# Attention and experts in one stage by slots, and one-hots of list entries by a comparison

## The chip, the cores and the metric

The kernel runs on one core of one Trainium2 chip. The metric is device time in microseconds (us) of one execution of the whole program. The kernel before takes 3001.99 us, the median of three runs (3001.71 to 3005.92). The engines are named as in the profile: PE is TensorE (PEld its weight loads), DVE is VectorE, ACT is ScalarE, POOL is GpSimd, SP is SyncE, which here only issues DMAs.

## The reference, cut to what matters

There are 10,000 nodes with 128 features. First a dense pass, then a graph attention that yields four scores a node, then a mixture of four experts of which each node uses two:

```python
y  = layernorm(x)
x1 = x + relu(adj @ (item_feat @ W_item.T + b_item) + y @ W_user.T + b_user)   # adj is 10000 x 10000
y  = layernorm(x1)
h  = (y @ W_gat)                                 # 16 = 4 heads x 4 experts
a_src, a_dst = (h * att_src).sum(-1), (h * att_dst).sum(-1)     # 4 heads each
e  = leaky_relu(a_src[src] + a_dst[dst], 0.2)    # 524288 edges and a loop for each node
ee = exp(e - segment_max(e, dst)[dst])
agg = segment_sum(h[src] * ee / segment_sum(ee, dst)[dst], dst) + b_gat
scores = layernorm(agg).reshape(M, 4, 4).mean(1) # over the heads
g   = softmax of the two largest scores, 0 for the other two experts
out = x1 + sum over experts of g[e] * (gelu(y @ W1[e] + b1[e]) @ W2[e] + b2[e])
```

An index beyond the last node is clamped to it. Only edges whose destination is one of the 10,000 nodes can change the output, and those with the clamped destination are counted in a histogram.

## The kernel before, in words

The nodes are tiled in batches of 512 (NB = 20 batches; the last has 272 rows), a batch in four blocks of 128 (UB = 4). The program is a row of stages; each has a program for every engine and ends on a barrier.

**Stage 1** (to 1957 us) reads the adjacency matrix, turns it on DVE, multiplies it on PE, and writes `x1_rows`, `normed_columns` (y, transposed) and `node_table` (a row of 24 values a node: h, a_src, a_dst) to DRAM. Beside it the edges are sorted into lists, six columns of 128 edges for each block: `source` holds the source node of each list entry, and `edge_lanes` in DRAM the destination's lane (0 to 127) within its block. In the tail of the stage (L980) the lane is masked off `source`. The change keeps this stage but for a few constants and two DVE instructions.

**Stage 2** (1957 to 2653 us) is the attention. A loop (`slots`) runs over the batches, 24 list columns (UT) each:

- POOL (L1156) gathers the 24 columns with 24 indirect DMAs into `gath`; ACT copies them to `held` (L1272), which frees one of the two `gath` buffers for the next gather.
- SP loads the lanes, spread over all partitions, to `lane_bc`; DVE compares them with the partition's number (L1388): `hotT` is a one-hot matrix, lane by entry. ACT turns it to `maskT`, 0 or -2^100 (L1265).
- DVE cuts the 4 gathered a_src values into three bfloat16 parts (`as_cut`); PE turns them in three groups of 8 columns (L1174, one PSUM buffer `turned_ps`), ACT copies the result to `asT` (L1256).
- PE spreads a_src over the lanes: `spread_as`, 32 matmuls of 12x128 by 12x384 (eight groups `tri` of four heads, L1196) into four PSUM buffers `as_rows`. For each, DVE adds the mask and takes the maximum (L1406). The matmul for a buffer waits until the maximum has read it.
- Between the groups, after tri 3, 5 and 7, PE also turns `hotT` to `hot`, entry by lane (`turn_hot`, L1186), and ACT copies it (L1286).
- DVE finishes the segment maximum (the instructions after the maxima, L1411 to L1423, "top" below); PE sends it back to the entries (`spread_am`, L1208, 24 matmuls of 24 columns), and DVE sums the three parts (L1342) and forms the logits, ACT their exponentials (L1250).
- One slot later DVE forms the payload, weight times h and the weight, in three bfloat16 parts (`payload`, L1355 on); PE sums it over the entries by `hot` (`gather_sum`, L1220); DVE adds the parts (`sums`, L1377) into `nd_all`.

DVE's order in slot i is hotT(i), logits(i-1), as_cut(i), payload(i-1), the 32 maxima of i, top(i), sums(i-1).

**Stage 3** (2653 to the end) is the experts. DVE first makes the gates of all 80 blocks at once (`center`, `rank_scores`, `share_gates`, L28 to L74, with one Sqrt and one Exp on ACT). The loop then runs over the batches: PE does `layer1`, eight float32 matmuls of 128x128 by 128x512 (L1547, four PSUM buffers `hid`), ACT the Gelu into `hidden` (L1597); for the batch before, after each second `layer1`, `layer2` of one block: a bias matmul with 3 rows (L1557) and eight float32 matmuls of 128 columns (L1561, four PSUM buffers `experts`). DVE adds the four experts times their gates to x1 (`combine`, four instructions a block, L1670), and ACT issues the store. Every engine works through its own list in order.

Of the kernel before, what the change touches and what calls it, by code (L numbers as in the profile page):

```python
# [76 lines left out]
def adj_ffn_kernel(nc, x, adj, item_feat, W_item, b_item, W_user, b_user, W_gat, att_src, att_dst, b_gat,  # L77
# [13 lines left out]
    LAST_ROWS = N - (NB - 1) * BATCH  # L91
    KT = NI // P
# [27 lines left out]
    HG = 8  # L120
    OUT_OF_LIST = 131072
# [11 lines left out]
    with ExitStack() as ctx:  # L133
# [12 lines left out]
        iota_blk = sb("iota_blk", [P, NBLK])  # L146
        clamp_count = sb("clamp_count", [P, NBLK])
        left_count = sb("left_count", [P, 1], I32)

        slot = sb("slot", [P, UC], I32)  # L150
        pay = sb("pay", [P, UC], I32)
        w_userT = sb("w_userT", [P, P])
        w_rows = sb("w_rows", [P, ROW])
        bias_user = sb("bias_user", [P, 1])
        h_items = sb("h_items", [P, KT, D])
        h_rest = sb("h_rest", [RES, D])


        source = sb("source", [P, NBLK * TPB], I32)
# [180 lines left out]
        with setup:  # L340
# [57 lines left out]
            def _(pool):  # L398
# [22 lines left out]
                pool.nop().then_inc(s_const, 1)  # L421

# [100 lines left out]
        with one:  # L523
# [27 lines left out]
            LAST_COLS = -(-LAST_ROWS // 32) * 32  # L551
# [328 lines left out]
            def _(dve):  # L880
# [93 lines left out]
                def tail(i, par):  # L974
# [4 lines left out]
                    dve.wait_ge(s_lists, 32)  # L979
                    v.tensor_scalar(source[:, :], source[:, :], (1 << SRC_BITS) - 1, None, ALU.bitwise_and)  # L980
# [21 lines left out]
        prep.close()  # L1002

# [6 lines left out]
        PARTS = 3  # L1010
# [6 lines left out]

        def slots(eng, body, tail=None):


            for i in range(3):
                body(i, i % 2)
            with eng.Fori(0, (NB - 4) // 2) as k:
                body(k * 2 + 3, 1)
                body(k * 2 + 4, 0)
            body(NB - 1, 1)
            if tail is not None:
                tail(NB, 0)

        def seen(i, par):  # L1030

            return i // 2 if isinstance(i, int) else (i - par) // 2

        def from_(i, least):

            return not isinstance(i, int) or i >= least

        nd_all = sb("nd_all", [P, NBLK, ND])

        two = ExitStack()  # L1040
        with two:
# [3 lines left out]
            def sem(name):  # L1045
                return two.enter_context(nc.semaphore(name))

            source_now = tsb("source_now", [P, 2, UT], I32)
# [5 lines left out]
            part_sel = tsb("part_sel", [PARTS * HEADS, HEADS, P], BF16)  # L1054

            gath = tsb("gath", [P, 2, UT, ROW])
            held = tsb("held", [P, 2, UT, ROW])
# [10 lines left out]
            tmp4 = tsb("tmp4", [P, UB, HEADS])  # L1068
            am_cut = tsb("am_cut", [P, UB, PARTS, 2 * HEADS], BF16)
            am_res = tsb("am_res", [P, UB, 2 * HEADS])  # L1070
            am_e = tsb("am_e", [P, UT, 2 * HEADS])
# [7 lines left out]
            nd = tsb("nd", [P, UB, ND])  # L1079

            as_ps = [two.enter_context(nc.psum_tensor(f"as_rows{k}", [P, TRI * P], F32)) for k in range(HEADS)]
            am_ps = [two.enter_context(nc.psum_tensor(f"am_rows{k}", [P, UT // 2 * PARTS * 2 * HEADS], F32))
                     for k in range(2)]
# [3 lines left out]
            s_in = sem("setup_loaded")  # L1087
            s_sel = sem("selectors_ready")
            s_past = sem("waits_passed")
            s_idx = sem("indices_copied")  # L1090
            s_gath = [sem(f"rows_gathered{k}") for k in range(2)]
            s_held = sem("rows_held")
# [5 lines left out]
            s_ht = sem("onehots_turned")  # L1098
            s_htc = sem("onehots_copied")
# [5 lines left out]
            s_amr = sem("am_read")  # L1105
# [4 lines left out]
            s_nd = sem("sums_read")  # L1110
            s_dve = sem("vector_step")
            SETUP_LOADS = 2

            def wait_alone(eng, s, value):

                eng.wait_ge(s, value)
                if not isinstance(value, int):
                    eng.nop().then_inc(s_past, 1)
# [3 lines left out]
            @block.sync  # L1122
            def _(sp):
                sp.dma_start(nodes[:, :, :], table.rearrange("(b p) c -> p b c", p=P)).then_inc(s_in, 16)
                sp.dma_start(last_row[:, :], table[N - 1, :].partition_broadcast(P)).then_inc(s_in, 16)

                def body(i, par):

                    if from_(i, 2):
                        wait_alone(sp, s_hotT, i - 1)  # L1130
                    lanes = lanes_dram[i * UB:(i + 1) * UB, :] if isinstance(i, int) else lanes_dram[bass.ds(i * UB, UB), :]
                    sp.dma_start(lane_bc[:, par, :], lanes.rearrange("b c -> (b c)").partition_broadcast(P)
                                 ).then_inc(s_bc[par], 16)

                slots(sp, body)

            @block.gpsimd
            def _(pool):

                nc.gpsimd.memset(part_sel[:, :, :], 0.0).then_inc(s_sel, 1)  # L1140
                for k in range(PARTS):
                    pool.wait_ge(s_sel, 1 + k)
                    nc.gpsimd.affine_select(out=part_sel[:, :, :], in_=part_sel[:, :, :], compare_op=ALU.not_equal,
                                            fill=1.0, base=-HEADS * k, pattern=[[-1, HEADS], [0, P]],
                                            channel_multiplier=1).then_inc(s_sel, 1)
# [18 lines left out]
            def _(pe):  # L1164
# [75 lines left out]
                def tail(i, par):  # L1240
                    gather_sum(i, 1 - par)
# [785 lines left out]
```

## Time and profile before

| | us | share |
|---|---|---|
| median of the runs shown | 3001.99 | |
| the profiled execution | 3000.41 | |
| its span, first to last instruction | 2998.7 | |
| PE busy | 2455.1 | 82% |
| DVE busy | 2324.1 | 78% |
| POOL busy | 1049.5 | 35% |
| ACT busy | 452.9 | 15% |
| mean granted PE clock | 0.859 of 2.4 GHz | |

Shares are of the span, an average over stages with different limits. The page cuts the span in 40 slices; the granted clock of PE in them is 8 or 9 tenths in stage 1, 5 in most of stage 2, and 9 again in stage 3.

### The profile page before, as it was taken

How to read it: one execution, taken by the hardware profiler on the slowest of the kernel's cores; microseconds unless marked ns; L12 is line 12 of the kernel's file. 1: busy time of each engine (PE TensorE's matmuls, PEld its weight loads, DVE VectorE, ACT ScalarE, POOL GpSimd, SP SyncE). 2: the span in 40 equal slices, each digit the busy share in tenths (PEclk: the TensorE clock that was granted, in tenths of full speed). 3: DMA queues.
4: the chain of work that ended last, by engine and by line, in shares of the span. 5: the costliest groups of instructions: out<-in, count | busy, mean ns of one | idle time of the engine just before them, and what ended most of it. 6: DMA issues, size and time to landing. Idle time of an engine off the chain costs nothing. (4 is left out here: it accounts for less than half of the span.)

```text
span 2998.7 us, 36882 instructions
## 1 busy us (share of the span) xinstructions
PE 2455.1 (82%) x9539; PEld 1289.1 (43%) x9539; DVE 2324.1 (78%) x4204; ACT 452.9 (15%) x714; POOL 1049.5 (35%) x1027
## 2 busy tenths in 40 slices
PE   3698898998888888699999999925665666569998
PEld 3233333343333333366556566812232233236666
DVE  6799998898999999877677777737787787783333
ACT  3000000000000000000000000013232322233332
POOL 4100000000000000377777777467777777700000
PEclk9899999999999999899999999955555555569999
DMA  6999999999999999799899998531111111111111
GB/s 117 214 251 270 255 259 262 257 251 253 245 224 245 236 234 235 156 209 206 186 229 198 198 213 187 114 73 31 31 31 41 31 31 31 19 32 53 52 42 45
DMA packets 872034, 468.29 MB, mean 156 GB/s; under 512 B 83233, under 2 KB 863601, under 8 KB 871362
## 3 DMA queue, kind: packets, MB, share of 16 engines
q1 hardware_dynamic: 434146, 241.47, 36.7%
q10 hardware_dynamic: 406432, 216.32, 32.0%
q0 software_dynamic: 31296, 8.92, 3.2%
q14 instruction: 127, 1.04, 0.1%
q8 instruction: 33, 0.54, 0.1%
HBM read 449.33 MB, written 17.20 MB: 156 GB/s over the span
## 5 line engine op out<-in xcount | busy, mean ns | idle before, releaser
L736 PE MATMUL acc<-turned,h_items 128*128 128x512 f32 (+1 forms) x3120 | 1412.0, 600 | 137.0 <-DVE turned L958 135.5
L736 PEld LDWEIGHTS acc<-turned,h_items 128*128 128x128 f32 x3120 | 581.6, 194 | 858.5 <-issue 577.0
L958 DVE STREAM_TRANSPOSE turned<-raw 128x2048 f32<-128x2048 f32 (+3 forms) x360 | 876.2, 2434 | 53.3 <-DMA raw<-in_adj_dram 46.8
L651 POOL DMA_INDIRECT edge_lists<-pay,slot x480 | 500.1, 1042 | 1181.7 <-DVEq L318 1011.5
L1156 POOL DMA_INDIRECT gath<-node_table,source_now x480 | 495.4, 1032 | 157.6 <-issue 140.2
L1406 DVE CUSTOM_DVE_ANT_0 junk<-as_rows,maskT 128x384 bf16<-128x384 f32 x640 | 312.3, 554 | 22.3 <-PE as_rows L1196 21.4
L1196 PE MATMUL as_rows<-asT,part_sel 12*128 12x384 bf16 x640 | 259.8, 506 | 12.3 <-DVE mx L1406 12.3
L1174 PE MATMUL turned_ps<-identb,as_cut 128*12 128x128 bf16 x480 | 61.1, 308 | 237.8 <-DVE as_cut L1311 215.7
L924 DVE TENSOR_TENSOR hot_lane<-lane_bf,iota_lane 128x1024 bf16<-128x1024 bf16 x184 | 123.9, 673 | 169.0 <-PE hist_ps L698 168.8
L1670 DVE SCALAR_TENSOR_TENSOR x1u<-experts,gate_now,x1u 128x128 f32<-128x128 f32 x316 | 110.5, 350 | 183.3 <-PE experts L1561 174.9
L698 PE MATMUL hist_ps<-hot_blk,hot_lane 128*128 128x80 bf16 x1472 | 240.6, 328 | 0.0
L698 PEld LDWEIGHTS hist_ps<-hot_blk,hot_lane 128*128 128x128 bf16 x1472 | 212.4, 146 | 64.5 <-issue 56.6
L1561 PE MATMUL experts<-w_sb,hidden 128*128 128x128 f32 x1264 | 163.8, 283 | 0.0
L1547 PE MATMUL hid<-yTu,w_sb 128*128 128x512 f32 (+1 forms) x320 | 149.5, 592 | 10.6 <-DMA yTu<-normed_columns 10.6
L1561 PEld LDWEIGHTS experts<-w_sb,hidden 128*128 128x128 f32 x1264 | 148.7, 193 | 18.1 <-issue 18.1
L1174 PEld LDWEIGHTS turned_ps<-identb,as_cut 128*12 128x12 bf16 x480 | 44.3, 124 | 252.0 <-issue 129.1
L1196 PEld LDWEIGHTS as_rows<-asT,part_sel 12*128 12x128 bf16 x640 | 65.1, 112 | 191.7 <-DVE mx L1406 157.0
L1597 ACT ACTIVATE hidden<-hid,b_sb 128x512 f32<-128x512 f32 (+1 forms) x160 | 105.9, 678 | 187.9 <-PE hid L1547 183.9
L792 ACT ACTIVATE rT<-acc,bias_user 128x512 f32<-128x512 f32 x20 | 13.8, 688 | 569.0 <-issue 551.3
L307 DVE TENSOR_TENSOR_SCAN bufA<-bufA,base 128x480 f32<-128x480 f32 x80 | 97.4, 1217 | 2.8
L1286 ACT ACTIVATE hot<-turned_ps 128x1024 bf16<-128x1024 bf16 x60 | 61.5, 1025 | 185.1 <-PE turned_ps L1186 185.1
L926 DVE TENSOR_TENSOR hot_blk<-blk_bf,iota_tail 128x640 bf16<-128x640 bf16 x184 | 89.2, 485 | 0.0
(245 smaller groups left out, 1726.3 us busy)
## 6 DMA issues: line engine op xcount, KB each, us to landing
raw<-in_adj_dram SPq DMA_DIRECT2D x456, 256.0 KB
raw<-in_adj_dram ACTq DMA_DIRECT2D x456, 256.0 KB
raw<-in_adj_dram ACTq DMA_DIRECT2D x228, 320.0 KB
raw<-in_adj_dram SPq DMA_DIRECT2D x228, 320.0 KB
lane_bc<-edge_lanes SPq DMA_DIRECT2D x20, 768.0 KB, 4.2
edge_lists<-pay,slot POOLq DMA_INDIRECT x480
gath<-node_table,source_now POOLq DMA_INDIRECT x480
x_rows<-x ACTq DMA_DIRECT2D x20, 256.0 KB
```

The lines of the kernel that those rows point to most:

```text
L651: nc.gpsimd.indirect_dma_start(lists, bass.IndirectOffsetOnAxis(ap=slot[:, j:j + 1], axis=0), pay[:, j:j + 1], None, bounds_check=NBLK * C ...
L698: mm = nc.tensor.matmul(hist_ps[:, :], hot_lane[:, idx % 2, :, j], hot_blk[:, idx % 2, :, j], start=False, stop=False, skip_group_check=True)
L736: mm = nc.tensor.matmul(acc[par][:, 0:cols], h_items[:, COFF[c] + b, :], t[:, 0:cols // 32, b, :], start=False, stop=False, skip_group_che ...
L924: v.tensor_tensor(hot_lane[:, idx % 2, :, :], lane_bf[:, key].unsqueeze(1).broadcast_to([P, P, HG]), iota_lane[:, :, :], ALU.is_equal)
L958: v.transpose(turned[:, c % NT, 0:n].rearrange("p (g w) -> p g w", g=groups), span[:, 0:groups, piece * nb * 32:(piece + 1) * nb * 32]).th ...
L1156: nc.gpsimd.indirect_dma_start(gath[:, par, t, :], None, table, bass.IndirectOffsetOnAxis(ap=source_now[:, par, t:t + 1], axis=0), bounds_ ...
L1196: nc.tensor.matmul(as_ps[h][:, :], part_sel[:, h, :], asT[:, tri * TRI * P:(tri + 1) * TRI * P], start=True, stop=True).then_inc(s_as, 1)
L1406: v.tensor_tensor_reduce(out=junk[:, h, :], in0=as_ps[h][:, :], in1=maskT[:, tri * TRI:(tri + 1) * TRI, :].rearrange("q t p -> q (t p)"), ...
L1547: nc.tensor.matmul(hid_ps[f % NHID][:, 0:cols], w1_sb[:, e, k * P:(k + 1) * P], yTu[:, par, 0:cols], start=True, stop=True).then_inc(s_hid, 1)
L1561: mm = nc.tensor.matmul(out_ps[b % NOUT][:, e, :], hidden[:, par, e * HALVES + k, b * P:(b + 1) * P], w2_sb[:, e, k, :], start=False, stop ...
L1597: nc.scalar.activation(hidden[:, par, f, 0:cols], hid_ps[f % NHID][:, 0:cols], ACT.Gelu, bias=b1_sb[:, e, k:k + 1]).then_inc(s_gelu, 1)
L1670: ins = v.scalar_tensor_tensor(out=x1u[:, par, b, :], in0=out_ps[b % NOUT][:, e, :], scalar=gate_now[:, par, b, e:e + 1], in1=x1u[:, par, ...
```

## The change: what it does

Stages 2 and 3 become one stage with 22 slots written out (no loop). In slot i attention works on batch i, `layer1` and Gelu on batch i as well, and the gates, `layer2` and `combine` on batch i-2. PSUM has eight banks: `as_rows` gets three buffers (four before), `hid` and `experts` one each (four before), the sent-back maximum one, `turned` one and `agg` one. The expert work stands at written-out places between the attention work of each engine:

```diff
-                turn_hot(i, par, (tri - 3) // 2)     # and its three copies on ACT
+                def body(i):                          # PE
+                    j = i - 2
+                    blocks = blocks_of(j) if j >= 0 else 0
+                    if i < NB:
+                        layer1(i, 0)
+                    if blocks > 0:
+                        layer2(j, 0)
+                    if i < NB:
+                        turn_as(i, 0)
+                        turn_as(i, 1)
+                        spread_as(i, 0)
+                        spread_as(i, 1)
+                        layer1(i, 1)
+                        turn_as(i, 2)
+                        spread_as(i, 2)
+                        layer1(i, 2)
+                        spread_as(i, 3)
+                    if blocks > 1:
+                        layer2(j, 1)
+                    if i < NB:
+                        spread_as(i, 4)
+                        layer1(i, 3)
+                        spread_as(i, 5)
+                        layer1(i, 4)
+                    if i == NB:
+                        gather_sum(i - 1)
+                    if blocks > 2:
+                        layer2(j, 2)
+                    if i < NB:
+                        spread_as(i, 6)
+                        layer1(i, 5)
+                        spread_as(i, 7)
+                        layer1(i, 6)
+                        if i >= 1:
+                            gather_sum(i - 1)
+                        layer1(i, 7)
+                    if blocks > 3:
+                        layer2(j, 3)
+                    if i < NB:
+                        spread_am(i)
```

With one buffer each, `layer1` waits for the Gelu of the one before it, and `layer2` for the `combine` of the block before it:

```diff
+                        pe.wait_ge(s_gelu, n)         # layer1, n = i * NF + f
+                        pe.wait_ge(s_comb, n)         # layer2, n = i * UB + b
+                        if n >= NAS:                  # spread_as, NAS = 3
+                            pe.wait_ge(s_mx, n - NAS + 1)
```

DVE's list in a slot, where `hots` now also makes `hot` by comparing the entry's lane with a row of lane numbers, and the gates are made batch by batch (9, 10 and 4 instructions on 4 to 64 values a partition):

```diff
+                def hots(i):
+                    dve.wait_ge(s_bc[i % 2], (i // 2 + 1) * 16)
+                    v.tensor_scalar(hotT[:, i % 2, :, :].rearrange("q t p -> q (t p)"), lane_bc[:, i % 2, :],
+                                    lane_col[:, 0:1], None, ALU.is_equal).then_inc(s_hotT, 1)
+                    if i >= 2:
+                        dve.wait_ge(s_agg, i - 1)
+                    v.tensor_tensor(hot[:, i % 2, :, :],
+                                    lane_entry[:, i * UT:(i + 1) * UT].unsqueeze(2).broadcast_to([P, UT, P]),
+                                    iota_row[:, :].unsqueeze(1).broadcast_to([P, UT, P]), ALU.is_equal
+                                    ).then_inc(s_hot, 1)
...
+                def body(i):                          # DVE; conditions for the first and last slots left out
+                    hots(i)
+                    gate_variance(j)                  # 9 instructions; j = i - 2
+                    logits(i - 1)                     # no L1342: PE adds the three parts in PSUM
+                    gate_ranks(j)                     # 10; waits for ACT's Sqrt
+                    cut(as_cut)
+                    payload(i - 1)                    # waits for ACT's Exp
+                    gate_shares(j)                    # 4; waits for ACT's second Exp
+                    combine(j, 0)
+                    for tri in range(6):
+                        maxima(i, tri)
+                    combine(j, 1)
+                    maxima(i, 6)
+                    maxima(i, 7)
+                    combine(j, 2)
+                    top(i)
+                    sums(i - 1)
+                    combine(j, 3)
```

ACT's list in a slot is the Sqrt of batch i-2, three masks, the Exp of the weights, the Exp of the gates, Gelu 0, the copies of `asT` 0 and 1, Gelu 1, copy 2, Gelu 2 to 7. `spread_am` becomes 72 matmuls of 8 columns that add up in PSUM. POOL gathers into three buffers, with the indices taken from `source` itself, and waits only for the payload of three batches before; `held` and its copy go. SP issues all loads and stores. `part_sel` and other constants are made in the stage before the first; the lane of each list entry is kept (`lane_entry`) in the tail of stage 1.

## Rows read from the trace of the kernel before

**Rows 1.** Stages 2, 3: us, then busy PE, PEld, DVE, ACT, POOL; clock; DMA.

```profile
1957.00:2653.00 696.00, 412.48 (x2560) 195.98 (x2560) 522.91 (x2026) 198.07 (x221) 502.27 (x504) 0.50 0.18 33
2653.00:2998.70 345.70, 320.79 (x1663) 205.83 (x1663) 142.74 (x376) 113.03 (x167) 0.20 (x1) 0.96 0.17 49
```

**Rows 2.** The page's costliest groups: the gathers (busy, mean ns | idle before, releaser).

```profile
L1156 POOL DMA_INDIRECT gath<-node_table,source_now x480 | 495.4, 1032 | 157.6 <-issue 140.2
```

**Rows 3.** Busy time by stretch: from one hotT to the next, an attention slot of DVE.

```profile
2222.03:2250.77 28.74, 20.72 (x128) 9.80 (x128) 25.87 (x102) 9.83 (x11) 21.76 (x23) 0.50 0.18 37
```

**Rows 4.** Timeline of DVE around that slot (start, us, instruction [idle before <- releaser]).

```profile
2215.70 0.17 DVE L1411 COPY am<-nodes 128x16 f32 x1
...
2218.39 0.41 DVE L1377 TENSOR_REDUCE nd<-agg 128x80 f32<-128x240 f32 x1
...
2222.97 0.81 DVE L1342 TENSOR_REDUCE am_e<-am_rows 128x96 f32<-128x288 f32 x2
...
2225.35 0.21 DVE L1307 CAST as_cut<-held 128x96 bf16<-128x96 f32 x1 [0.69 <-ACT held L1272]
...
2230.60 0.23 DVE L1372 TENSOR_TENSOR own<-own,own_b 128x64 f32<-128x64 f32 x1
2231.25 0.56 DVE L1406 CUSTOM_DVE_ANT_0 junk<-as_rows,maskT 128x384 bf16<-128x384 f32 x1 [0.42 <-PE as_rows L1196]
...
2235.38 0.56 DVE L1406 CUSTOM_DVE_ANT_0 junk<-as_rows,maskT 128x384 bf16<-128x384 f32 x1 [0.21 <-PE as_rows L1196]
```

**Rows 5.** The page's costliest groups: a bfloat16 comparison of two tensors in stage 1.

```profile
L924 DVE TENSOR_TENSOR hot_lane<-lane_bf,iota_lane 128x1024 bf16<-128x1024 bf16 x184 | 123.9, 673 | 169.0 <-PE hist_ps L698 168.8
```

**Rows 6.** Timeline: a float32 product, second operand repeated along its innermost dimension.

```profile
2667.07 1.49 DVE L1655 TENSOR_TENSOR tmp<-nd_all,inv 128x1280 f32<-128x1280 f32 x1
```

**Rows 7.** Timeline of stage 3, clock granted in full.

```profile
2784.92 1.51 DVE L1670 SCALAR_TENSOR_TENSOR x1u<-experts,gate_now,x1u 128x128 f32<-128x128 f32 x4 [2.51 <-PE experts L1561]
...
2786.53 0.39 PE L1557 MATMUL experts<-b_parts,onesb 3*128 3x512 bf16 x1
...
2788.74 1.88 PE L1547 MATMUL hid<-yTu,w_sb 128*128 128x512 f32 x4
```

**Rows 8.** Timeline of stage 3, clock at half.

```profile
2665.37 0.34 PEld L1547 LDWEIGHTS hid<-yTu,w_sb 128*128 128x128 f32 x1 [0.52 <-issue]
...
2695.78 0.58 PE L1557 MATMUL experts<-b_parts,onesb 3*128 3x512 bf16 x1 [6.22 <-DVE x1u L1670]
...
2699.86 2.37 PE L1547 MATMUL hid<-yTu,w_sb 128*128 128x512 f32 x4
```

**Rows 9.** Timeline of stage 2: maxima and spreads hand over, batch 0.

```profile
2001.19 0.56 DVE L1406 CUSTOM_DVE_ANT_0 junk<-as_rows,maskT 128x384 bf16<-128x384 f32 x1 [4.24 <-PE as_rows L1196]
...
2001.90 1.84 PE L1196 MATMUL as_rows<-asT,part_sel 12*128 12x384 bf16 x4 [0.28 <-DVE mx L1406]
...
2004.63 3.09 PE L1196 MATMUL as_rows<-asT,part_sel 12*128 12x384 bf16 x8
2005.16 0.56 DVE L1406 CUSTOM_DVE_ANT_0 junk<-as_rows,maskT 128x384 bf16<-128x384 f32 x1
...
2007.65 1.03 PE L1186 MATMUL turned_ps<-identb,hotT 128*128 128x128 bf16 x8
```

**Rows 10.** Busy time by stretch: PE busy throughout with spreads and turns.

```profile
2003.00:2017.00 14.00, 13.66 (x58) 5.59 (x57) 13.79 (x59) 3.37 (x4) 10.65 (x12) 0.50 0.10 9
```

**Rows 11.** Timeline of ACT: a mask; a change of table, and the Gelu after it.

```profile
2225.13 1.04 ACT L1265 ACTIVATE maskT<-hotT 128x1024 bf16<-128x1024 bf16 x1
...
2676.98 1.28 ACT L1597 ACT_TABLE_LOAD   x1
2678.27 3.12 ACT L1597 ACTIVATE hidden<-hid,b_sb 128x512 f32<-128x512 f32 x5
```

**Rows 12.** Timeline of DVE: the first as_cut of stage 2, the last combine.

```profile
1995.67 0.21 DVE L1307 CAST as_cut<-held 128x96 bf16<-128x96 f32 x1 [23.91 <-ACT held L1272]
...
2989.72 1.51 DVE L1670 SCALAR_TENSOR_TENSOR x1u<-experts,gate_now,x1u 128x128 f32<-128x128 f32 x4 [0.79 <-PE experts L1561]
```

More of the change, by code:

```diff
@@ L1016, in adj_ffn_kernel @@
         ND = HE + HEADS
[L1018 to L1038, printed above, removed]
+        NG = 3
+        NX = 4
+        NHB = 3
+        NAS = 3
+        LAST_BLOCKS = -(-LAST_ROWS // P)
+        LAST = NB + 1
         two = ExitStack()
@@ new lines, in adj_ffn_kernel @@
+            agg16 = tsb("agg16", [P, UB, HE])
+            sq16 = tsb("sq16", [P, UB, HE])
+            inv = tsb("inv", [P, UB, HEADS])
+            col = tsb("col", [P, 4, UB])
+            score = tsb("score", [P, UB, EXP])
+            duel = tsb("duel", [P, UB, EXP, EXP])
+            order = tsb("order", [P, UB, EXP])
+            below = tsb("below", [P, UB, EXP])
+            gexp = tsb("gexp", [P, UB, EXP])
+            gate = tsb("gate", [P, UB, EXP])
+            as_ps = [two.enter_context(nc.psum_tensor(f"as_rows{k}", [P, TRI * P], F32)) for k in range(NAS)]
@@ L1093, in adj_ffn_kernel @@
+            s_tie = sem("tie_ready")
+            s_gath = [sem(f"rows_gathered{k}") for k in range(NG)]
             s_bc = [sem(f"lanes_spread{k}") for k in range(2)]
@@ new lines, in _ @@
+                ffn_rows(0)
+                sp.dma_start(w2_sb[:, :, :, :], W2.rearrange("e (k f) c -> f e k c", f=P)).then_inc(s_w2, 16)
+                for i in range(1, NB):
+                    lanes(i)
+                    ffn_rows(i)
+                    if i >= 3:
+                        store(i - 3)
+                for i in range(NB - 3, NB):
+                    store(i)
+                for k in range(NX):
+                    over = 16 if k == (NB - 1) % NX and LAST_ROWS % P else 0
+                    sp.wait_ge(s_outst[k], (NB - k + NX - 1) // NX * 16 + over)
@@ L1289, in tail, with gelu @@
-                def tail(i, par):
-                    weights(i)
-                slots(act, body, tail)
+                def gelu(i, f):
+                    act.wait_ge(s_hid, i * NF + f + 1)
+                    if f == 0 and i >= NHB:
+                        act.wait_ge(s_ex, (i - NHB + 1) * UB)
+                    e, k = divmod(f, HALVES)
+                    nc.scalar.activation(hidden[:, i % NHB, f, 0:cols_of(i)], hid_ps[:, 0:cols_of(i)], ACT.Gelu,
+                                         bias=b1_sb[:, e, k:k + 1]).then_inc(s_gelu, 1)
@@ L1696, in adj_ffn_kernel @@
+                for i in range(LAST + 1):
+                    body(i)
         ALL_COLS = EC
```

732 lines of the change are left out of this document (317 added, 415 removed).

## The prediction

> **What bounds the kernel now.** I read the busy time by stretch first. Stage 1, up to 1957 us, stays as it is. Stage 2 takes 696 us with DVE busy for 523, POOL for 502 and PE for 412 at half clock (1.2 GHz); stage 3 takes 346 us with PE busy for 321 at nearly full clock (2.4 GHz) and DVE for 143 [rows 1]. So the stages have different limits, and joined they could lie beside each other. The groups tell what the limit of stage 2 is: a gather takes 1.032 us and (157.6/480) 0.33 us of idle before it, mostly issue; 24 of them are 32.7 us, and 20 slots 653 of the 696 us [rows 2]. DVE, with an attention slot done in 28.7 us from one hotT to the next, waits for the gathered rows [rows 3, 4]. Stage 3 is PE's: DVE waits 2.51 us for each block's experts and then works 1.51 [rows 7]. The question is which engine's list becomes the longest in a joined slot.
>
> **DVE's list in a joined slot.** In the 28.7 us of [rows 3] DVE waits 0.69 for the gathered rows, 0.42 for the first maximum and three times about 0.21 for PE [rows 4]: 27.0 us of work and its links. To these:
> - L1342 goes: -0.85 [rows 4].
> - `hot` by comparison: 3072 bfloat16 values a partition. No row has its operand pattern. The comparison of [rows 5] has three times fewer elements and takes 0.673, so at most 2.0 us at its rate, but its elements lie side by side; the product of [rows 6] repeats each value along the innermost dimension, as `lane_entry` is repeated, and takes 1.49 for 1280, thus 3.6 at its rate. I take 3.4, near the row with the same pattern, with 2.0 as the other end. The Trainium skill (Vector Engine (DVE) Microarchitecture Reference, Performance modes) says that a two-source operation on 2-byte values in which one input repeats one element runs at one element a cycle, not two; no run here shows it yet. By its 0.96 GHz an estimate is 3.2 us and a start.
> - Gates, 23 instructions on 4 to 64 values: 0.23 each, as the last small product of the slot [rows 4]: 5.3.
> - Four `combine`s of 1.51 [rows 7]: 6.0.
>
> Sum: 27.0 - 0.85 + 3.4 + 5.3 + 6.0 = 40.9 us. That alone is over POOL's 32.7, so the gathers are no longer the limit.
>
> **What DVE waits for.** This is where the forecast is decided. DVE takes a maximum each (2005.16 - 2001.19 - 0.15 of waiting)/8 = 0.48 us; a maximum starts 0.53 after its spread has started, and a spread that needs its buffer starts 0.71 after the maximum that frees it [rows 9]. Spreads at half clock come every 0.38 (eight from 2004.63 to 2007.65). With three buffers the fourth spread of a group starts 0.53 + 0.71 = 1.24 after the first, PE is free 0.38 later, and if it then does expert work of length L, the next maximum starts 1.24 + 0.38 + L + 0.53 = 2.15 + L after the first spread; DVE has finished its four at 0.53 + 4 x 0.48 = 2.45. So DVE stands for L - 0.3 at every piece of expert work between two groups. The pieces at half clock: a `layer1` is two passes of 0.34 + 0.52 = 0.86, that is 1.71, and a `layer2` 2699.86 - 2695.78 = 4.08 [rows 8]; at full clock 0.94 and 2788.74 - 2786.53 = 2.21 [rows 7]. One turn of 8 columns is 0.97 [rows 9]. At half clock, in the order of PE's list:
> - turn 2 and `layer1`(1), L = 2.7: 2.4. `layer1`(2): 1.4. `layer2`(1) between groups 3 and 4, 4.08: 3.8. `layer1`(3): 1.4.
> - `layer2`(2) must wait until DVE has combined block 1, which stands behind the maxima of group 5, and the spreads of group 6 are behind it on PE: 0.2 + 4.08 + 0.53 = 4.8, hidden by nothing. `layer1`(5): 1.4.
> - At the end `layer2`(3) waits for block 2's combine; behind the last spread PE has `layer1`(6), a gather sum (24 matmuls of 60 columns: 1440, where a turn's 1024 take 0.97, so 1.4), `layer1`(7) and `layer2`(3): 9.3; DVE has the last maximum, a combine, top (2.7 [rows 4]) and sums (0.8): 6.0. It stands 3.3.
>
> Sum at half clock 18.5. At full clock, if a spread's result then comes 0.45 after its start and PE is free after 0.2, DVE stands for L - 0.7: 0.7, 0.2, 1.5, 0.2, 2.75, 0.2 and 0, together 5.5.
>
> The start of a slot adds little. DVE needs hots 0.9 + 3.4, variances 9 x 0.23, logits (three small instructions) 0.9, ranks 10 x 0.23 and as_cut 1.2, thus 10.9 us, to the payload; as_cut and payload together are 2225.35 to 2230.83, 5.5 [rows 4]. In that time ACT does the Sqrt after the variances (at 6.4), three masks of nearly 1 us, a table change of 1.28 and the Exp, and ends at 11.3 [rows 11]: DVE waits 0.45. Next ACT changes to the Gelu's table and does one, then the first copy of `asT`; the first spread stands ready at 16, before DVE comes to it at 17.9. The Trainium skill (ScalarE: Activation LUTs, What ACT_TABLE_LOAD costs) counts a drain of 1.38 us on top of the load's 1.28. The trace disagrees: the Gelu starts 0.01 us after the load has ended [rows 11]. By the page DVE would wait 1.4 us longer for the payload in each slot, 25 us in all.
>
> **Which clock.** In 14 us of stage 2 in which PE was busy for 13.66 with spreads and turns, 1.2 GHz was granted [rows 10]; in stage 3, with expert work alone, 0.96 of 2.4 [rows 1]. The new slot mixes both, and after `layer1`(0) and `layer2`(0) PE stands idle until as_cut, some 6 us. In stage 3 a gap of 6.22 ahead of a bias matmul left it at half clock for the whole `layer2` behind it [rows 8]. So I take the groups at half clock as far as `layer2`(2), and full clock from its end to the end of the slot, where expert work lies close together. DVE then stands 2.4 + 1.4 + 3.8 + 1.4 + 4.8 + 0.2 = 14.0, and the slot is 40.9 + 0.45 + 14.0 = 55.3 us.
>
> **The sum.** Slot 0's as_cut at 1995.7 [rows 12] is kept (POOL's preparation before it moves away, worth a few us at most, not counted). The first maximum 5.5 later [rows 9, 12]; 32 maxima without `layer2`: 15.3 + 2.4 + 4 x 1.4 = 23.3; top 2.7: 2027.2. Slot 1, no gates: hots 4.3, logits 0.9, as_cut 1.2, payload 4.3, maxima 23.3, top and sums 3.5: 2064.7. Slots 2 to 19: 18 x 55.3 = 995: 3060. Slot 20: gates, logits and payload with a first combine 12.3, then three `layer2` and combine in turn, as each waits for the other: 3 x (4.08 + 0.2 + 1.51) = 17.3: 3089.7. Slot 21: gates 5.8, a combine 1.5, two turns of 5.8: 3108.6. The store after the last combine 2998.7 - 2991.2 = 7.5 [rows 12]: 3116. The profiled execution took 3000.41, 1.7 more than its span, and the median is 1.6 above it: **3119 us**, 117 more than before (3.9%). What stage 2 and 3 took, 1042 us, becomes 1159.
>
> In other words: of the 345 us that the join saves as a stage, the 18 full slots give back 18 x (55.3 - 32.7) = 407, and the first and last slots the rest.
>
> **Rivals.**
> - *Half clock throughout the slot.* Speaks for it: the idle start and [rows 10]. DVE stands 18.5, the slot is 59.8: 81 us more, 3200.
> - *Full clock early, and the change is faster.* If the expert work between the spreads keeps PE's clock up, the waits shrink. From `layer1`(2) on at full clock: 2.4 + 0.2 + 1.5 + 0.2 + 2.75 + 0.2 = 7.3, a slot of 48.6; the tails shrink by 9: about 2990. At full clock in all groups: 46.8 a slot, slots 0 and 1 ten less: 2947. It decides at a slot of 48.8 (the fixed parts, 2122 us, from 3000). For it: expert work alone was granted full clock; against it: the idle start in every slot and the spreads between. With `hot` at 2.0 us 28 less.
> - *Full clock from `layer2`(1) on*, between the two: about 52 a slot, 3060; it lies in the forecast's own range.
> - *The gathers stay the limit* (the change doesn't lengthen DVE's list as I think): 32.7 a slot, about 2760. DVE's 40.9 from rows speaks against it; a start without any wait would still be 41.3 a slot, 2870.
>
> **How the numbers follow.** Forecast with a range of its own (3050 to 3160): 0.41. Half clock throughout: 0.20. Full clock early: 0.32, of which 0.06 within 0.2% (6 us, about what a measurement of this kernel can tell from no change). The gathers or no waits at all: 0.02. Close to no change by other errors: 0.01, other slower outcomes 0.04. So faster 0.28, same 0.07, slower 0.65. The range of 8 in 10 reaches from full clock in all groups to half clock throughout: 2945 to 3195.
>
> **What would show it.** The `hot` comparison at about 3.4 us (2.0 would be the other end); 23 small gate instructions at 0.2 to 0.25; 22 slots, 18 of them 55 us from one hotT to the next; before the maxima that follow `layer2`(1) and (2), waits of DVE for the spread of 3.8 and 4.8 us; PE's clock at half through the first groups. POOL idle between its gathers. Waits of 1.5 and 2.8 there, and a clock near full, would make the forecast wrong on the faster side; a wait for ACT's Exp well over 0.5 us would be a step that I have missed.

## The result, and the profile after

The changed kernel takes 3121.32 us, the median of four runs (3117.07 to 3124.50), against 3003.37 for the kernel before in the same comparison: a ratio of 1.0391, 95% interval 1.0373 to 1.0409. The forecast was 3119. The profiled execution took 3124.5, its span is 3122.8. From POOL's first gather to the end, what were stages 2 and 3 took 2998.70 - 1961.38 = 1037.3 us; the joined stage takes 1148.0 (busy time by stretch; us, then busy PE, PEld, DVE, ACT, POOL; clock; DMA):

```profile
1974.79:3122.80 1148.01, 858.64 (x4703) 467.50 (x4703) 771.83 (x2805) 314.78 (x401) 497.26 (x480) 0.64 0.17 35
```

The page's costliest groups, of the changed kernel. Where POOL stood 157.6 us ahead of its gathers, mostly to issue them [rows 2], it now stands 487.7, most of it for buffers that DVE has not yet finished with; DVE stands 247.9 for the spreads; PE's layer1 has a mean of 899 ns for each of its two passes, a mix of two clocks, as the rows further down show:

```profile
L1218 POOL DMA_INDIRECT gath<-node_table,source x480 | 497.3, 1036 | 487.7 <-DVE pay_cut L1430 340.8
L1498 DVE CUSTOM_DVE_ANT_0 junk<-as_rows,maskT 128x384 bf16<-128x384 f32 x640 | 316.6, 554 | 247.9 <-PE as_rows L1243 247.8
L1277 PE MATMUL hid<-yTu,w_sb 128*128 128x512 f32 (+1 forms) x320 | 257.8, 899 | 19.6 <-DMA yTu<-normed_columns 18.8
```

One joined slot on DVE, from hotT at 2412.61 to the next at 2467.22, thus 54.61 us (13 of the 17 slot lengths from slot 2 to 19 are within 0.1 of it): the timeline's rows in which DVE waited, with the two one-hots in front. The waits add up to 14.33, and DVE's own list is 54.61 - 14.33 = 40.28:

```profile
2412.61 1.01 DVE L1445 TENSOR_SCALAR hotT<-lane_bc,lane_col 128x3072 bf16<-128x3072 bf16 x1
2413.54 3.35 DVE L1449 TENSOR_TENSOR hot<-lane_entry,iota_row 128x3072 bf16<-128x3072 bf16 x1
...
2423.74 0.21 DVE L1466 COPY pay_e<-weight 128x96 f32<-128x96 f32 x1 [0.45 <-ACT weight L1349]
...
2436.70 0.56 DVE L1498 CUSTOM_DVE_ANT_0 junk<-as_rows,maskT 128x384 bf16<-128x384 f32 x1 [2.54 <-PE as_rows L1243]
...
2440.29 0.56 DVE L1498 CUSTOM_DVE_ANT_0 junk<-as_rows,maskT 128x384 bf16<-128x384 f32 x1 [1.59 <-PE as_rows L1243]
...
2445.69 0.56 DVE L1498 CUSTOM_DVE_ANT_0 junk<-as_rows,maskT 128x384 bf16<-128x384 f32 x1 [3.41 <-PE as_rows L1243]
...
2448.01 0.56 DVE L1498 CUSTOM_DVE_ANT_0 junk<-as_rows,maskT 128x384 bf16<-128x384 f32 x1 [0.31 <-PE as_rows L1243]
...
2455.94 0.56 DVE L1498 CUSTOM_DVE_ANT_0 junk<-as_rows,maskT 128x384 bf16<-128x384 f32 x1 [4.51 <-PE as_rows L1243]
...
2458.25 0.56 DVE L1498 CUSTOM_DVE_ANT_0 junk<-as_rows,maskT 128x384 bf16<-128x384 f32 x1 [0.31 <-PE as_rows L1243]
...
2465.80 1.51 DVE L1565 SCALAR_TENSOR_TENSOR x1u<-experts,gate,x1u 128x128 f32<-128x128 f32 x4 [1.21 <-PE experts L1291]
```

ACT ahead of the payload, in the same slot (the wait of 0.45 above): the table's load, and the Exp that it was loaded for:

```profile
2422.11 1.28 ACT L1349 ACT_TABLE_LOAD   x1
2423.40 0.31 ACT L1349 ACTIVATE weight<-logit 128x128 f32<-128x128 f32 x1
```

The same slot by stretch, from the end of the slot before on. Behind the five busy times stands the granted clock as a share of 2.4 GHz. It is full for spread_am and layer1(0) (2408 to 2414) and falls inside layer2(0), with PE busy throughout (2414 to 2417.5); in the idle time that follows the rows give 1.00 up to 2421, and 0.50 from the turns on. It is 0.50 through turns, spreads and layer1 (2423 to 2441), rises at the end of layer2(1) (2441 to 2450), is back at half for layer1(4) and most of layer2(2), rises at its end, is at half again for layer1(6), and is full for the slot's end, with layer1(7) and layer2(3):

```profile
2408.00:2414.00 6.00, 6.00 (x94) 4.15 (x92) 4.45 (x15) 1.97 (x2) 0.00 (x0) 1.00 0.06 18
2414.00:2417.50 3.50, 3.50 (x17) 3.25 (x16) 3.43 (x4) 0.00 (x0) 0.00 (x0) 0.55 0.88 263
2418.00:2421.00 3.00, 0.00 (x0) 0.00 (x0) 2.62 (x14) 1.96 (x3) 0.00 (x0) 1.00 0.45 147
...
2423.00:2433.00 10.00, 5.16 (x24) 2.23 (x24) 8.99 (x33) 4.68 (x7) 4.04 (x4) 0.50 0.05 5
2433.00:2441.00 8.00, 7.96 (x21) 2.48 (x21) 3.87 (x17) 2.39 (x3) 6.04 (x6) 0.50 0.12 9
2441.00:2446.00 5.00, 4.98 (x21) 3.67 (x21) 1.59 (x7) 0.00 (x0) 4.02 (x4) 0.59 0.11 10
2446.00:2450.00 4.00, 3.35 (x8) 1.19 (x9) 3.69 (x17) 0.69 (x1) 3.02 (x3) 0.81 0.10 9
2450.00:2456.00 6.00, 5.64 (x22) 3.73 (x20) 1.38 (x6) 0.69 (x1) 4.54 (x5) 0.56 0.11 10
2456.00:2462.00 6.00, 5.33 (x28) 2.17 (x27) 5.55 (x23) 1.27 (x2) 2.50 (x3) 0.73 0.10 10
2462.00:2467.22 5.22, 5.22 (x99) 4.22 (x97) 3.56 (x16) 2.07 (x3) 0.00 (x0) 0.98 0.00 0
```

Between layer2(1) and layer1(4) the clock rises and falls again while PE stands only 0.34 us at a time; layer1(3) ran at full clock and layer1(4) at half:

```profile
2446.58 1.13 PE L1277 MATMUL hid<-yTu,w_sb 128*128 128x512 f32 x2
...
2448.63 0.49 PE L1243 MATMUL as_rows<-asT,part_sel 12*128 12x384 bf16 x1 [0.34 <-DVE mx L1498]
2449.05 2.08 PE L1277 MATMUL hid<-yTu,w_sb 128*128 128x512 f32 x2
```

One thing lies outside the stages that the change touches: the first gather starts at 1974.79, not at 1961.38. That is 13.4 us later, although POOL no longer makes `part_sel` and copies indices ahead of it (from 1957.51 to 1961.38, 3.9 us). Stage 1 is 17.3 us longer by its last DMA issue on POOL, which the forecast did not have. The kernel before, then the changed one:

```profile
1951.24 0.53 POOL L660 DMA_DIRECT2D edge_lanes<-bufB  x1 [33.25 <-DVE bufB L982]
...
1961.38 1.12 POOL L1156 DMA_INDIRECT gath<-node_table,source_now  x1 [0.88 <-POOL source_now L1152]
```

```profile
1968.52 0.53 POOL L678 DMA_DIRECT2D edge_lanes<-bufB  x1 [36.02 <-DVE bufB L1003]
1974.79 1.07 POOL L1218 DMA_INDIRECT gath<-node_table,source  x1 [5.74 <-POOLq L542]
```

### The profile page after: what moved, and what is told of

Read it like the earlier page. It is cut to its first block and busy times, and to the rows that moved or that the text cites. A ratio compares the mean times of both kernels' runs of the same rounds, so it can differ in the third digit from the quotient of the medians.

```text
span 3122.8 us, 35064 instructions
## 1 busy us (share of the span) xinstructions
PE 2584.2 (83%) x10019; PEld 1355.6 (43%) x10019; DVE 2431.6 (78%) x4609; ACT 456.5 (15%) x727; POOL 1041.7 (33%) x1008
## 5 line engine op out<-in xcount | busy, mean ns | idle before, releaser
L1218 POOL DMA_INDIRECT gath<-node_table,source x480 | 497.3, 1036 | 487.7 <-DVE pay_cut L1430 340.8
L1498 DVE CUSTOM_DVE_ANT_0 junk<-as_rows,maskT 128x384 bf16<-128x384 f32 x640 | 316.6, 554 | 247.9 <-PE as_rows L1243 247.8
L1243 PE MATMUL as_rows<-asT,part_sel 12*128 12x384 bf16 x640 | 225.9, 434 | 63.3 <-DVE mx L1498 60.4
L1277 PE MATMUL hid<-yTu,w_sb 128*128 128x512 f32 (+1 forms) x320 | 257.8, 899 | 19.6 <-DMA yTu<-normed_columns 18.8
L1291 PE MATMUL experts<-w_sb,hidden 128*128 128x128 f32 x1264 | 253.2, 382 | 0.0
L1291 PEld LDWEIGHTS experts<-w_sb,hidden 128*128 128x128 f32 x1264 | 235.5, 288 | 31.9 <-issue 31.9
L1243 PEld LDWEIGHTS as_rows<-asT,part_sel 12*128 12x128 bf16 x640 | 54.7, 103 | 263.8 <-DVE mx L1498 159.4
L1565 DVE SCALAR_TENSOR_TENSOR x1u<-experts,gate,x1u 128x128 f32<-128x128 f32 x316 | 110.7, 350 | 53.1 <-PE experts L1291 43.7
L1277 PEld LDWEIGHTS hid<-yTu,w_sb 128*128 128x128 f32 x320 | 65.5, 255 | 54.7 <-issue 52.3
```

Of the source, the lines that this page charges most:

```text
L1218: nc.gpsimd.indirect_dma_start(gath[:, i % NG, t, :], None, table, bass.IndirectOffsetOnAxis(ap=source[:, n:n + 1], axis=0), bounds_check= ...
L1243: nc.tensor.matmul(as_ps[n % NAS][:, :], part_sel[:, h, :], asT[:, tri * TRI * P:(tri + 1) * TRI * P], start=True, stop=True).then_inc(s_a ...
L1277: nc.tensor.matmul(hid_ps[:, 0:cols_of(i)], w1_sb[:, e, k * P:(k + 1) * P], yTu[:, i % 2, 0:cols_of(i)], start=True, stop=True).then_inc(s ...
L1291: mm = nc.tensor.matmul(out_ps[:, e, :], hidden[:, i % NHB, e * HALVES + k, b * P:(b + 1) * P], w2_sb[:, e, k, :], start=False, stop=(k == ...
L1498: v.tensor_tensor_reduce(out=junk[:, h, :], in0=as_ps[n % NAS][:, :], in1=maskT[:, tri * TRI:(tri + 1) * TRI, :].rearrange("q t p -> q (t ...
L1565: ins = v.scalar_tensor_tensor(out=x1u[:, i % NX, b, :], in0=out_ps[:, e, :], scalar=gate[:, b, e:e + 1], in1=x1u[:, i % NX, b, :], op0=AL ...
```

## The experiments

**Stage 1's buffers moved, the kernel before.** The change allocates 2496 bytes a partition of new constants ahead of stage 1's load buffers.

```
         left_count = sb("left_count", [P, 1], I32)
+        unused = sb("unused", [P, 624])
```

> The kernel before, with an unused tensor of 2496 bytes a partition allocated ahead of stage 1's buffers, which moves them to the addresses that they have in the changed kernel. Stage 1 ended some 17 us later in the changed kernel's trace, and its loads moved 247 GB/s instead of 251 between 300 and 900 us. Theory 1: the place of the load buffers in SBUF sets this rate: about 3020 us, and the node table's last load lands near 1968 instead of 1951. Theory 2: it comes from the added work of the changed kernel (constants on POOL, two more steps on DVE ahead of the gathers) or is chance: 3003 us, within 6.

Measured: 3015.61 us, 1.0049 of the kernel before (1.0033 to 1.0066); first gather at 1976.58. An unused tensor alone costs 14 us. With 4096 bytes in place of 2496:

> The kernel before with an unused tensor of 4096 bytes a partition (2496 in the first such run) ahead of stage 1's buffers. Theory 1 (the rate of stage 1's loads depends on the address by a pattern of 4096 bytes or a divisor of it): 3002, within 5. Theory 2 (any shift from the first addresses, or the shift itself as it grows, costs): 3014 to 3022. In between, 3006 to 3010, would leave it open.

Measured: 3001.10, ratio 0.9999 (0.9989 to 1.0008), first gather at 1964.44. So stage 1's time depends on where its buffers lie in SBUF: a shift of 2496 bytes costs 14 us, one of 4096 nothing. A pattern that repeats after 4096 bytes or a divisor of that fits, and is not shown; nor is which of the shifted buffers counts, though the rates at the end of this document point to the loads. And the changed kernel, with 1600 unused bytes to make up 4096:

> The changed kernel with 1600 unused bytes a partition ahead of stage 1's buffers, so that these lie 4096 bytes above where they are in the kernel before. Theory 1 (the address alone made stage 1 longer in the changed kernel): first gather at 1961 to 1964 instead of 1974.8, the joined stage unchanged at 1148 us, 3106 to 3111 in all. Theory 2 (constants and steps that the change adds to stage 1 made it longer): 3118 to 3124.

Measured: 3105.88, ratio 1.0342 (1.0320 to 1.0364). POOL's first gather, at 1974.79 in the changed kernel, with the padding:

```profile
1958.98 1.07 POOL L1219 DMA_INDIRECT gath<-node_table,source  x1 [5.77 <-POOLq L543]
```

From there to the end it is 3107.00 - 1958.98 = 1148.0 us, as in the changed kernel. Of the 118 us by which the change is slower, some 12 to 16 are the address (118 - 106, and 3121.32 - 3105.88 across two comparisons), and about 106 (3105.88 - 2999.39, the kernel before beside it) the joined stage by itself. Single traces scatter: the first gather starts anywhere from 1970.06 to 1982.27 in the five runs with the changed kernel's stage 1 (those below among them), and from 1958.98 to 1968.42 in the three with the padding. The two ranges don't meet, but the size is better read from the medians.

**The one-hots alone.** In the kernel before, the comparison on DVE comes in, the turns on PE go:

```
+                    v.tensor_tensor(hot[:, par, :, :], entries.unsqueeze(2).broadcast_to([P, UT, P]),
+                                    iota_row[:, :].unsqueeze(1).broadcast_to([P, UT, P]), ALU.is_equal
+                                    ).then_inc(s_hot, 1)
...
-                        if tri in (3, 5, 7):
-                            turn_hot(i, par, (tri - 3) // 2)
```

> The kernel before with one part of the change alone: the one-hots of entries made by the comparison on VectorE, right behind hotT, and the three turns on TensorE with their copies on ScalarE gone; the stages stay apart. Theory 1: the gathers set stage 2's pace at 32.7 us a slot, DVE's 28.0 of work and short waits plus 3.35 stay below it: same time, 3003 within 9. Theory 2: DVE's list is on the path of the gathers (the rows are copied out late, or the maxima then collide): up to 20 x 3.35 = 67 us more, 3070.

Measured: 3060.96, ratio 1.0196 (1.0179 to 1.0213); first gather at 1975.90. So about 14 of the 59 us are again stage 1's (the two new tensors shift its buffers by 1216 bytes, and its loads move 247 GB/s between 300 and 900 us, as with the unused tensor), and 45 are stage 2's, 2.2 a slot. Neither theory had the cause. POOL's copies of the indices, one a slot, were 32.9 us apart on average (1960.30 to 2584.84 in 19 slots); now they are 35.1 apart (1974.83 to 2642.74). The gathers are busy for 541.3 us, 45.9 more than in [rows 2], with the same idle time ahead of them:

```profile
L1162 POOL DMA_INDIRECT gath<-node_table,source_now x480 | 541.3, 1128 | 157.6 <-issue 140.2
```

The timeline of the same run, all engines, shows why. A gather that takes 1.0 elsewhere takes 2.96 and 3.72 when it starts under the comparison, and ends 0.86 and 0.88 behind it:

```profile
2213.29 3.34 DVE L1378 TENSOR_TENSOR hot<-lane_entry,iota_row 128x3072 bf16<-128x3072 bf16 x1
2214.53 2.96 POOL L1162 DMA_INDIRECT gath<-node_table,source_now  x1 [0.30 <-issue]
...
2251.67 3.35 DVE L1378 TENSOR_TENSOR hot<-lane_entry,iota_row 128x3072 bf16<-128x3072 bf16 x1
2252.18 3.72 POOL L1162 DMA_INDIRECT gath<-node_table,source_now  x1 [0.30 <-issue]
```

So the comparison holds up POOL, whose list is the limit of that kernel's stage 2. The Trainium skill (SBUF — State Buffer, SBUF: two separate sides) tells of a port pair that one of DVE and GpSimd locks for a whole instruction, and of DMAs issued from GpSimd that can't get their descriptors written while DVE holds it. The trace agrees as far as it shows the gather ending behind the comparison; which port it was no run here shows. In the slot of the changed kernel above, POOL's gathers run from 2427.93 to 2459.12, clear of the comparison (2413.54 to 2416.89), and it costs nothing there.

**The idle start of the slot filled.** The changed kernel, with layer2(0) done three times over:

```
+                    for again in range(3 if b == 0 else 1):
                         nc.tensor.matmul(out_ps[:, :, :], onesb[:, :], b2_parts[:, :], start=True, ...
```

> The changed kernel, with layer2(0) done three times over instead of once (the same result), so that PE works through most of the 5.7 us in which it stands idle ahead of as_cut. Theory 1 (the prediction's): the idle start of the slot is why the first groups run at half clock; with it filled the groups up to layer2(1) run at full clock, the waits of 2.5, 1.6 and 3.4 us become about 1.2, 0.3 and 1.5, the slot 54.6 becomes about 50, and the time is 3040, at best 3035. Theory 2: the spreads and turns themselves (little work for PE in each, and waits between) bring the clock down whatever came before: the slot stays within 1 us of 54.6, 3120 to 3135, and layer2(0)'s own repeats show full clock while the first groups show 0.5.

Measured: 3122.24, and a slot of 54.61, the same to the hundredth. Its stretches from 2407.50 to 2436 (the first is the filled start, the third holds the first groups of spreads with layer1(1)), and DVE's waits there:

```profile
2407.50:2418.00 10.50, 9.69 (x63) 7.63 (x59) 9.71 (x30) 4.07 (x5) 0.00 (x0) 0.84 0.47 151
2418.00:2428.00 10.00, 3.99 (x24) 1.55 (x24) 9.03 (x32) 4.56 (x7) 4.05 (x4) 0.75 0.05 5
2428.00:2436.00 8.00, 7.96 (x21) 2.50 (x21) 3.88 (x17) 2.39 (x3) 6.10 (x7) 0.50 0.12 9
```

```profile
2431.58 0.56 DVE L1500 CUSTOM_DVE_ANT_0 junk<-as_rows,maskT 128x384 bf16<-128x384 f32 x1 [2.54 <-PE as_rows L1243]
...
2435.16 0.56 DVE L1500 CUSTOM_DVE_ANT_0 junk<-as_rows,maskT 128x384 bf16<-128x384 f32 x1 [1.59 <-PE as_rows L1243]
```

The first turns and the first three spreads now ran at full clock (0.61 us for eight turns, against 1.02; 0.66 for three spreads, against 1.14). Then PE stood 2.92 us for DVE's maxima, and behind that the spreads ran at half:

```profile
2422.18 0.66 PE L1243 MATMUL as_rows<-asT,part_sel 12*128 12x384 bf16 x3
2425.75 2.40 PE L1243 MATMUL as_rows<-asT,part_sel 12*128 12x384 bf16 x5 [2.92 <-DVE mx L1500]
```

The outcome is theory 2's, and the idle time ahead of as_cut doesn't decide the waits. That idle time has no part in the clock is not shown: the run leaves PE idle for 2.81 us between the turns and for 2.92 behind the first spreads. The changed kernel's own slot shows only that the clock also falls without such a gap, inside layer2(0) and ahead of layer1(4).

**Two layer2 made light.** The changed kernel without the expert products of layer2(1) and layer2(2) in batches 0 to 17, only their bias matmuls:

```
+                    if b in (1, 2) and i < NB - 2:
+                        mm = nc.tensor.matmul(out_ps[:, :, :], onesb[:, :], b2_parts[:, :], start=True, stop=True, ...
+                    for e in range(0 if b in (1, 2) and i < NB - 2 else EXP):
```

> The changed kernel with layer2(1) and layer2(2) of batches 0 to 17 cut to their bias matmul of 0.38 us (their expert products are left out). Theory 1 (waits of DVE are L - 0.3 behind each piece, and 0.5 + L behind layer2(2)): 3.4 becomes 0.1 and 4.5 becomes 1.1, 6.7 us a slot, 18 slots 121: about 3000 us. Theory 2: it is layer2's dense work that lifts the clock; without it layer1(3) and layer1(5), now at full clock with waits of 0.3, go to half clock and cost 1.4 each, and layer1(7), layer2(3) slow down: 2.2 to 4 of the 6.7 are given back, 3040 to 3070. Theory 3: the gathers or ACT take over: not below 3100.

Measured: 3058.07, ratio 1.0190 (1.0170 to 1.0210); a slot of 51.2, 3.4 less and not 6.7. The waits behind the two pieces fell from 3.41 to 0.33 and from 4.51 to 1.44, 6.2 in all, but those behind layer1(3) and layer1(5) rose from 0.31 to 1.59 each. PE is busy nearly throughout and stays at half clock from the first spread to layer1(6), with no expert products between (its stretches, and the first of DVE's two waits of 1.59; the other is at 2483.73):

```profile
2469.00:2475.00 6.00, 5.96 (x13) 1.57 (x12) 4.00 (x16) 0.77 (x2) 4.56 (x5) 0.50 0.12 11
2475.00:2480.00 5.00, 4.63 (x10) 1.26 (x9) 3.32 (x12) 1.22 (x2) 4.00 (x4) 0.50 0.12 10
2480.00:2485.00 5.00, 4.96 (x11) 1.24 (x10) 3.27 (x13) 0.69 (x1) 3.78 (x5) 0.50 0.12 10
```

```profile
2475.27 0.56 DVE L1501 CUSTOM_DVE_ANT_0 junk<-as_rows,maskT 128x384 bf16<-128x384 f32 x1 [1.59 <-PE as_rows L1243]
```

Theory 2 again: between the groups it was layer2 that lifted the clock, and PE's being busy alone did not. But layer2 is not the only work behind which it rises. In this run it also rises behind the gather sum, whose 24 matmuls have no expert products ahead of them since layer2(0); layer1(6) ran at half, layer1(7) at full:

```profile
2484.78 2.08 PE L1277 MATMUL hid<-yTu,w_sb 128*128 128x512 f32 x2
2486.65 1.33 PE L1265 MATMUL agg<-pay_cut,hot 128*128 128x60 bf16 x24
2487.82 1.10 PE L1277 MATMUL hid<-yTu,w_sb 128*128 128x512 f32 x2
```

**The comparison left out.** The changed kernel, with

```
+                        v.nop().then_inc(s_hot, 1)
+                        return
```

so that the comparison is left out in slots 2 to 19.

> The changed kernel without the comparison that makes hot in slots 2 to 19 (the one-hots of slots 0 and 1 are used again, so the sums of those slots are of the wrong entries). Theory 1 (DVE's own list sets the slot, its waits for PE are added to it): 3.35 us less in each of 18 slots, 60 in all: 3061. Theory 2 (PE's list, busy for 42.7 of the 54.6 us, sets it, and DVE's waits would grow by what is taken out): less than 20 us, 3100 or more.

Measured: 3061.20, 60.1 less, and a slot of 51.20, 3.41 less. The waits for PE keep their sizes (2.54, 1.59, 3.33, 0.31, 4.47, 0.31, 1.20): DVE's list with its waits is the slot, and what is taken from the list comes off in full.

**The expert work put together.** PE's list of a slot becomes as below. The three PSUM banks of the spreads take layer2's blocks 1 to 3; the experts run a slot later, with a fourth hidden buffer and a second one of the gates. DVE's list changes with it (the four combines stand ahead of the maxima), and so does ACT's, so that this run prices the new order as a whole:

```
+                    for b in range(UB):
+                        if b < blocks:
+                            layer2(j, b)
+                        if on:
+                            layer1(i, b)
+                        if b == 0 and 1 <= i <= NB:
+                            spread_am(i - 1)
...
+                        turn_as(i, 0)
+                        layer1(i, 4)
+                        turn_as(i, 1)
+                        spread_as(i, 0, range(NAS))
+                        turn_as(i, 2)
+                        layer1(i, 5)
...
```

> The changed kernel with PE's list put in another order, nothing left out. All four layer2 and the first four layer1 of a slot stand close together behind the last spread of the slot before, while DVE does the work that needs no spread (its top, sums, one-hots, gates, logits, payload and the four combines, 25 us); the four layer2 write four PSUM banks (three of them those of the spreads), so none waits for a combine; the experts run one slot later. Between groups of spreads only layer1(6) and layer1(7) are left. Theory 1 (PE's clock follows what it is doing, not the idle time ahead): the expert work runs at full clock for most of the stretch, 4 x 2.2 + 4 x 1.1 and some 3 us at half clock at its start, and is done before DVE needs the first spreads; the spreads run at half clock but keep up with DVE (four in 1.65 us, four maxima in 1.92); DVE's 40.3 us get waits of 2 x 1.6 and some 0.5: slot 44, 17 slots 180 less: 2930 to 2960, faster than before. Theory 2 (half clock holds in the expert stretch too): 4 x 4.1 + 6 x 2.1 and the turns are over 30 us, PE's list sets the slot at 50 to 52: 3050 to 3090, slower than before.

Measured: 2941.49, ratio 0.9795 (0.9778 to 0.9811): faster than both. And with the padding:

> The same as the kernel with the expert work together, with 1600 bytes a partition more ahead of stage 1's buffers, so that these lie 4096 bytes above their addresses in the kernel before instead of 2496. Theory 1 (the rate of the loads of stage 1 depends on the address by a pattern of 4096 bytes or a divisor): stage 1 ends at 1951 again and the time is 12 to 17 us below the one without the padding. Theory 2 (it depends on the address in another way, or on what else is there): same time within 6 us.

Measured: 2925.87, ratio 0.9745 (0.9728 to 0.9761), 15.6 below; the first gather is at 1968.42, where 1982.27 was without the padding. A slot takes 45.75 on average, from slot 3 to 19 (the profiled execution, 2935.28, was the slowest of the four). Of the padded run, one slot by stretch (the expert stretch at full clock, then the spreads at half), and DVE's waits in it, 4.64 in all with a second 1.59 at 2562.13, where the changed kernel has 14.33 (this slot is one of the shorter ones, 44.94; 40.30 are left for DVE's list):

```profile
2530.20:2540.00 9.80, 9.80 (x101) 7.54 (x98) 8.71 (x18) 4.37 (x6) 6.82 (x5) 1.00 0.07 10
2540.00:2545.00 5.00, 2.45 (x12) 0.73 (x10) 4.47 (x20) 4.12 (x6) 0.00 (x0) 1.00 0.05 14
...
2550.00:2555.00 5.00, 4.55 (x8) 0.99 (x7) 4.80 (x21) 0.85 (x2) 3.86 (x4) 0.50 0.28 91
```

```profile
2536.80 1.51 DVE L1567 SCALAR_TENSOR_TENSOR x1u<-as_rows,gate,x1u 128x128 f32<-128x128 f32 x4 [0.65 <-PE as_rows L1297]
...
2556.63 0.56 DVE L1500 CUSTOM_DVE_ANT_0 junk<-as_rows,maskT 128x384 bf16<-128x384 f32 x1 [1.59 <-PE as_rows L1247]
...
2573.75 1.51 DVE L1567 SCALAR_TENSOR_TENSOR x1u<-experts,gate,x1u 128x128 f32<-128x128 f32 x4 [0.81 <-PE experts L1297]
```

**One layer1 more in the stretch, and the first combine later.** The padded kernel, with PE's list as below and DVE's first combine behind the one-hots (not shown):

```
+                        if on and b == 0:
+                            layer1(i, 0)
                         if b < blocks:
                             layer2(j, b)
                         if on:
-                            layer1(i, b)
+                            layer1(i, b + 1)
```

> The padded kernel with the expert work together, two things moved: layer1(0) ahead of layer2(0), so that five layer1 stand between the four layer2 and only one, layer1(7), is left between groups of spreads; and the first combine of a slot behind the one-hots, not ahead of them. Theory 1 (DVE's 40.3 us plus its waits is the slot): one wait of 1.59 and the wait of some 1.3 ahead of the first combine go, 2.9 us a slot, 17 slots 49 less: 2877 us, slot 42.9. Theory 2 (the dense stretch now ends too late for as_cut's turns, and the wait comes back ahead of the first maximum): 1.5 us a slot or less, 2900 to 2926.

Measured: 2920.62, ratio 0.9740 (0.9723 to 0.9756): 5 below the last, and a slot of 45.6 on average. This is theory 2 in its size and not in its place: one wait of 1.59 went, but DVE now comes to the second and third combine before PE, and waits 1.65 to 3.05 and 1.65 there. The intervals of this kernel and the last overlap.

## Why the prediction was right, step by step

- **DVE's list of 40.9 us**: 40.28 measured. The comparison took 3.35 (3.4 taken; the 2.0 at the other end is out). That agrees with the Trainium skill's rule on a repeated element (Vector Engine (DVE) Microarchitecture Reference, Performance modes). The 23 instructions of the gates take 5.29 (5.3 taken), a combine 1.51. That this list and not POOL's is the limit, the run without the comparison shows.
- **Waits of L - 0.3 at half clock, 0.5 + L behind layer2(2)**: right as a rule. A layer1 at half clock was sized too small: it takes 2.00 (2437.75 to 2439.75), where 1.71 was taken from a weight load and the idle time ahead of it, and DVE waits 1.59 for 1.4. The terms that the forecast names for full clock (0.45 and 0.2) add up to L - 0.56 and not L - 0.7; 0.31 behind a layer1 of 1.06 is what came. In sum the waits are 14.33 against 14.45, but that the sums agree is luck, for the parts do not: layer1(3) 0.31 for 1.4, layer2(1) 3.41 for 3.8 and layer2(2) 4.51 for 4.8 on one side, layer2(3) 1.21 for 0 (layer1(6) ahead of it still ran at half clock), and 0.1 to 0.2 each on three waits on the other.
- **Which clock**: the weakest step. The first groups did run at half clock, as forecast; "the idle start in every slot" as the reason is not borne out. Filling 4.7 us of it changed no wait (54.61), though gaps of 2.81 and 2.92 us stayed behind it; and the clock had already fallen once before the idle start, inside layer2(0), with PE busy. Full clock was expected from layer2(2)'s end on. It rose behind layer2(1) already, fell again among spreads and layer1, rose behind layer2(2) and fell once more: layer1(3) and (5) at full, layer1(4) and (6) at half. Only behind the gather sum was it full to the slot's end. The forecast's stretches were near enough in sum; the rival with full clock from layer2(1) on had the place of the first rise right, and not that it falls again. What in the work decides stays open.
- **No drain beside the table's load**: the load at 2422.11 takes 1.28 and the Exp starts at 2423.40; the masks ahead of it end at 2422.09. DVE waited 0.45 for it, as forecast. The 1.4 more of the Trainium skill (ScalarE: Activation LUTs, What ACT_TABLE_LOAD costs) is not there.
- **The sum**: the first as_cut came at 2011.35 (1995.7 forecast), 15.7 later, 13.4 of it the first gather's (stage 1 17.3 longer, POOL's preparation of 3.9 gone); from there to slot 2 at 2085.25 it took 73.9 (69.0), so 4.9 more; slots 2 to 19 took 985.5 to 3070.76 (995), 9.5 less; the rest 52.0 (56), 4.0 less. That is 3122.8 for 3116. The median is 1.5 below the profiled span, where the forecast added 3.3. So the 2 us between forecast and time are a balance: 15.7 and 4.9 too little, 13.5 and 4.8 too much. "Stage 1 stays as it is" is the step that was wrong by the most, and by the medians of the runs with and without padding some 15 us of that are not added work but an address.
- **The rivals**: half clock throughout (59.8 a slot) and full clock early (48.6) both stay out at 54.61; the point from which it decides, 48.8 a slot, fits the regrouped kernel, whose 45.75 come out faster than before even with stage 1's shift (2941). The rival in which the gathers stay the limit comes to 2712 by its own 32.7 a slot (3119 less 18 x 22.6), not to 2760; either is far from the measured time.

## What to carry to other kernels

When two stages with different limits are joined, write down the list of the engine that will be longest, and beside it what that engine does while each piece of the other engine's work runs: 14 us a slot went into pieces of expert work placed where DVE had nothing but spreads to wait for, and some 9 of them came back by placing the same pieces beside DVE's own work and giving layer2 four banks. A change that adds constants can move the buffers of stages that it doesn't touch, which cost some 15 us here; a run of the kernel before with an unused tensor of the same size prices that. And an instruction moved to DVE is to be weighed against GpSimd's DMAs too, where these are the limit.

## What the runs showed of the hardware

- Stage 1's loads, of 256 and 320 KB, moved 251 GB/s between 300 and 900 us with the buffers at their first place, 247 with 1216 or 2496 bytes ahead of them and 250 with 4096: 14 us over the stage. What in the address decides was not tried further.
- A gather issued on POOL under DVE's comparison of 3072 values took 2.96 and 3.72 us instead of 1.0, and ended 0.86 and 0.88 behind it.
- The granted clock stayed at 0.50 with PE busy 5.96 of 6 us with spreads and layer1. It rose at the end of layer2's sixteen matmuls, and, in the run with two layer2 made light, behind the 24 of the gather sum. It was 1.00 for 9.8 us in which layer2, layer1 and the small matmuls of spread_am stood close together, and yet fell inside layer2(0), in 3.5 us in which PE was never idle. So a busy PE is not enough for full clock here, and idle time not needed for its fall; what in the work decides was not isolated.
